# Feed-forward output offsets moved to the front of the sum, sums signalled by pairs of row tiles, and four of five node tiles finished inside the message loop

**Profile.** How to read it: one execution, slowest core, us unless ns; L and a number is a source line. 1 busy time by engine, 2 the same in 40 slices (tenths; PEclk the granted TensorE clock), 3 DMA queues, 4 the chain that set the end, 5 groups by cost and what they waited for, 6 DMA issues and landing times.

```text
span 1197.9 us, 16435 instructions
## 1 busy us (share of the span) xinstructions
PE 989.8 (83%) x5215; PEld 693.1 (58%) x5215; DVE 651.0 (54%) x1780; ACT 390.3 (33%) x595; POOL 23.2 (2%) x40
## 2 busy tenths in 40 slices
PE   2599898898887999799886687987686399999586
PEld 2588554454335767677655536765355277777365
DVE  6778798898647777640213863134862631111460
ACT  0000588676543344211200332116742221111011
POOL 5000000000000000000000000000000000000100
PEclk9999899899898999799897799987887699999778
DMA  8000000000000000011000000210000002222001
GB/s 259 19 1 1 1 1 1 1 1 2 1 1 1 1 1 1 2 53 61 27 1 1 0 1 27 62 53 1 1 1 0 1 27 62 61 61 66 4 18 39
DMA packets 13760, 27.53 MB, mean 23 GB/s; under 512 B 1540, under 2 KB 3808, under 8 KB 13320
## 3 DMA queue, kind: packets, MB, share of 16 engines
q1 hardware_dynamic: 13704, 26.78, 7.4%
HBM read 26.13 MB, written 0.64 MB: 22 GB/s over the span
## 4 chain that ended last, share of the span: by engine, by line
PE 70%; DVE 18%; ACT 5%; issue 4%; DMA 1%; DVEq 0%; SPq 0%; ACTq 0%
PE PS L1075 13%; PE PS L1049 13%; PE PS L966 6%; PE PS L793 5%; PE PS L855 4%; PE PS L1136 2%; PE PS L747 2%; PE PS L770 2%; PE PS L741 2%; PE PS L1251 2%; PE PS L955 2%; PE PS L904 2%; PE PS L836 1%; PE PS L892 1%; PE PS L1147 1%
## 5 line engine op out<-in xcount | busy, mean ns | idle before, releaser
L1049 PE MATMUL PS<-XT,wtile 128*128 128x500 f32 (+1 forms) x576 | 170.6, 441 | 0.8 <-ACT gateT_ids L718 0.8
L1075 PE MATMUL PS<-wtile,hid_all 128*125 128x256 f32 x720 | 167.7, 381 | 4.3 <-DVE hid_all L1747 3.7
L1049 PEld LDWEIGHTS PS<-XT,wtile 128*128 128x128 f32 x576 | 100.5, 197 | 74.1 <-issue 69.3
L1075 PEld LDWEIGHTS PS<-wtile,hid_all 128*125 128x125 f32 x720 | 129.7, 188 | 23.2 <-DVE big L1733 4.0
L558 ACT ACTIVATE hid_all<-PS,cols 128x625 f32<-128x625 f32 x72 | 56.2, 783 | 254.5 <-PE PS L1049 188.0
L1747 DVE TENSOR_TENSOR hid_all<-hid_all,big 128x625 f32<-128x625 f32 x48 | 38.8, 811 | 155.7 <-ACT hid_all L558 155.6
L966 PE MATMUL PS<-big 125*125 125x257 f32 x384 | 106.2, 387 | 0.0
L793 PE MATMUL PS<-hid_all 128*125 128x176 bf16 (+11 forms) x520 | 79.0, 299 | 8.2 <-DVE hid_all L1484 8.1
L793 PEld LDWEIGHTS PS<-hid_all 128*125 128x125 bf16 x520 | 66.4, 145 | 16.9 <-DVE hid_all L1484 9.5
L1587 DVE TENSOR_SCALAR big<-big,node_id 125x500 bf16<-125x500 f16 x248 | 67.9, 345 | 7.7 <-PE PS L855 6.8
L1447 DVE TENSOR_SCALAR hid_all<-node_iota,id 125x125 bf16<-125x125 f16 (+2 forms) x280 | 65.8, 311 | 8.8 <-PE PS L773 6.9
(11 more groups left out here) (388 smaller groups left out, 1506.5 us busy)
## 6 DMA issues: line engine op xcount, KB each, us to landing
wtile<-in_wffn SPq DMA_DIRECT2D x72, 256.0 KB, 2.5
rows<-in_rows SPq DMA_DIRECT2D x1, 1728.5 KB, 16.1
wmat<-in_wmat SPq DMA_DIRECT2D x1, 1483.0 KB, 14.1
rows<-in_rows SPq DMA_DIRECT2D x1, 1300.0 KB, 16.0
X<-in_x SPq DMA_DIRECT2D x1, 625.0 KB
out_x<-X SPq DMA_DIRECT2D x1, 625.0 KB
wout<-in_wout SPq DMA_DIRECT2D x1, 512.0 KB, 17.1
big<-in_idxrow SPq DMA_DIRECT2D x2, 156.2 KB
```

The costliest lines, as they stand in the source:

```text
L1049: ins = mm(wide(2 * (u % 2))[:, c0:c1, :], wtile[:, u, h * 128:h * 128 + 128], XT[:, h, c0 * P:c1 * P], start=(h == 0), stop=(h == 1 and n ...
L1075: ins = mm(yv(j), src[:, u % 2, j * P:j * P + P], wtile[:, u, 256:512], start=first and j % 2 == 0, stop=False, skip_group_check=True)
```

**Starting point.**

- time, median of 3 runs: 1198.88 us (1197.13 to 1199.36)
- profiled execution, time / span: 1199.65 / 1197.9 us
- busy share of the span: PE 83%, DVE 54%, ACT 33%, POOL 2%
- chain that ended last, by engine: PE 70%, DVE 18%, ACT 5%, issue 4%
- its largest lines: PE L1075 13%, PE L1049 13%, PE L966 6%
- mean granted clock: 0.910
- DVE after the last message matmul (ends 482.74 us): L1717 x5 0.93, L1718 0.19, L1720 x5 2.05, L1723 1.49, bn_stats L1358 x5 1.73 us
- VectorE work at the seam of two node tiles in the message loop: 0.84 to 2.43 us (score_weights)

**Task.**

```python
x = x + _L0_gnn_ref(_layernorm(x), src, dst, ...)   # messages of 20000 edges, softmax, segment_sum
x = x + _L0_ffn_ref(...)     # 32 experts, the best one of each node, relu(out)
x = x + _L1_gnn_ref(...)     # three GCN layers
x = x + _L1_ffn_ref(...)     # GAT routing, 4 experts, top 2
x = x + _L2_gnn_ref(...)     # 8 attention heads and an output head
x = x + _L2_ffn_ref(...)     # 8 experts, top 2
x = x + _L3_gnn_ref(...)     # GCN layer, then h @ W_lin + b_lin
x = x + _L3_ffn_ref(...)     # one dense feed-forward on selected nodes
...
    # every feed-forward, for each expert e with gate g:
    out = out + g[..., None] * (act(x @ W1[e] + b1[e]) @ W2[e] + b2[e])
```

**Modification.** Three things are done. The products of gates and `b2` become the first matmuls into `yv` (`bias`), directly ahead of the loop of hidden tiles; the last "down" then ends the sum, and signals after row tiles 1, 3 and 4, on which VectorE's additions wait one pair at a time (`row_summed`). The matmuls of the last GCN layer and of `wlin` signal in the same way; in the first of these VectorE does offset, relu, residual and `bn_stats` for each row tile, in the second `b_lin` is added to `X` before the wait. In the message stage `finish_nodes` does division, residual and `bn_stats` of one node tile; tiles 0 to 3 are done inside the loop, each one node tile late, and ScalarE gets a Sqrt on a constant ahead of the copies of the transposed counts. GpSimd's wait before `tri` goes to the last "down" of the third feed-forward.

```diff
@@ GpSimd
-            pool.wait_ge(S["y_ready"], 3)
+            pool.wait_ge(S["y_used"], FFN_BASE[3])
@@ ScalarE
+            s.activation(std[:, 0:1], ones_col[0:P, :], ACT.Sqrt)
             for g in range(7):
                 act.wait_ge(S["ct_psum"], g + 1)
@@ TensorE, ffn(n)
+                def bias():
+                    for j in range(J):
+                        lhs = gateT[0:E, j * P:j * P + P] if n < 3 else ones_row[:, 0:P]
+                        mm(yv(j), lhs, b2[0:E, n, :], start=j % 2 == 0, stop=False, skip_group_check=True)
+
-                def down(i, u, first):
+                def down(i, u, last):
                     for j in range(J):
                         ins = mm(yv(j), src[:, u % 2, j * P:j * P + P], wtile[:, u, 256:512],
-                                 start=first and j % 2 == 0, stop=False, skip_group_check=True)
+                                 start=False, stop=last, skip_group_check=True)
+                        if last and j in (1, 3):
+                            ins.then_inc(S["y_ready"], 1)
                     ins.then_inc(S["y_used"], 1)
@@
                     up_off(0, 0)
+                    bias()
                 elif n < 3:
                     up(0, 0, True)
                     up(0, 1, True)
                     gate_rows(n, 4 * n - 4)
+                    bias()
                 else:
                     up(0, 0, True)
+                    bias()
                 body(0, True, False)
...
                 body(T // 4 - 1, False, True)
-                for j in range(J):
-                    lhs = gateT[0:E, j * P:j * P + P] if n < 3 else ones_row[:, 0:P]
-                    ins = mm(yv(j), lhs, b2[0:E, n, :], start=False, stop=True, skip_group_check=True)
-                ins.then_inc(S["y_ready"], 1)
@@ TensorE, last GCN layer (and the same at wlin)
-                    ins.then_inc(S["last_psum"], 1)
+                        if j in (1, 3, 4):
+                            ins.then_inc(S["last_psum"], 1)
@@ VectorE
+            def finish_nodes(m):
+                count = [5 * m]
+                def made(ins):
+                    count[0] += 1
+                    ins.then_inc(S["node_step"], 1)
+                    dve.wait_ge(S["node_step"], count[0])
+                made(v.tensor_scalar(s5a[:, m:m + 1], PS[0:P, m, 256:257], 0.5, None, ALU.max))
+                made(v.reciprocal(s5a[:, m:m + 1], s5a[:, m:m + 1]))
+                made(v.scalar_tensor_tensor(out=XN[:, m, :], in0=PS[0:P, m, 0:D], scalar=s5a[:, m:m + 1],
+                                            in1=XN[:, m, :], op0=ALU.mult, op1=ALU.add))
+                made(v.tensor_tensor(X[:, m, :], X[:, m, :], XN[:, m, :], ALU.add))
+                made(v.bn_stats(stats[:, m, :], X[:, m, :]))
@@
                     messages(end, lambda q: usual_node_tiles(8 * end + q))
                     score_weights(2 * m + 1)
+                    if m > 0:
+                        dve.wait_ge(S["msg_used"], 8 * per * m + SEAM)
+                        finish_nodes(m - 1)
...
             dve.wait_ge(S["msg_used"], NT1)
-            (division, residual of all five node tiles)
+            finish_nodes(J - 1)
@@
-            def add_y():
+            def row_summed(n, j):
+                if j % 2 == 0:
+                    if j < 4:
+                        dve.wait_ge(S["y_ready"], 2 * n + j // 2 + 1)
+                    else:
+                        dve.wait_ge(S["y_used"], FFN_BASE[n] + FFN_TILES[n])
+
+            def add_y(summed):
                 for j in range(J):
+                    summed(j)
                     ins = v.tensor_tensor(X[:, j, :], X[:, j, :], yv(j), ALU.add)
@@ last GCN layer
-            dve.wait_ge(S["last_psum"], 1)
             for j in range(J):
-                ins = v.tensor_tensor(XN[:, j, :], yv(j), row("gcn_b2"), ALU.add)
+                dve.wait_ge(S["last_psum"], 1 + j // 2)
+                link(v.tensor_tensor(XN[:, j, :], yv(j), row("gcn_b2"), ALU.add))
+                link(v.scalar_tensor_tensor(out=X[:, j, :], in0=XN[:, j, :], scalar=0.0, in1=X[:, j, :], op0=ALU.max,
+                                            op1=ALU.add))
+                ins = v.bn_stats(stats[:, j, :], X[:, j, :])
             link(ins)
-            link(v.scalar_tensor_tensor(out=X[:], in0=XN[:], scalar=0.0, in1=X[:], op0=ALU.max, op1=ALU.add))
-            layernorm(3)
+            layernorm(3, J)
@@ after wlin
-            dve.wait_ge(S["last_psum"], 2)
-            add_y()
             link(v.tensor_tensor(X[:], X[:], mid_b(row("b_lin"), J), ALU.add))
+            add_y(lambda j: dve.wait_ge(S["last_psum"], 4 + j // 2))
```

More of the change, by code:

```diff
@@ L247, in last_b @@
             return ap.unsqueeze(2).to_broadcast([ap.shape[0], ap.shape[1], n])
-        names = """consts usual_ready usual_psum usual_known rest_step rest_onehot rest_used x_in idx_in table_in l0_in rest_in out_done
+        names = """consts node_step usual_ready usual_psum usual_known rest_step rest_onehot rest_used x_in idx_in table_in l0_in rest_in out_done
             vector_step pool_step hs16_set
@@ L1088, in body @@
                             up(i + 1, 0, False)
-                        down(i, u, first and u == 0)
+                        down(i, u, last and u == 3)
                 if n == 0:
@@ L1354, in split, with moments @@
                 link(v.tensor_tensor(parts[2], rest, parts[1], ALU.subtract))
-            def moments(src):
-                for j in range(J):
+            def moments(src, done=0):
+                for j in range(done, J):
                     ins = v.bn_stats(stats[:, j, :], src(j))
-                link(ins)
+                if done < J:
+                    link(ins)
                 for j in range(J):
@@ L1362, in moments, with normalize @@
                 link(ins)
-            def normalize(k):
-                moments(lambda j: X[:, j, :])
+            def normalize(k, done=0):
+                moments(lambda j: X[:, j, :], done)
                 v.tensor_scalar_add(veps[:], mv[:, :, 1], EPS).then_inc(S["var_ready"], 1)
@@ L1372, in normalize, with layernorm @@
                     ins.then_inc(S["ln_rows"], 1)
-            def layernorm(k):
-                normalize(k)
+            def layernorm(k, done=0):
+                normalize(k, done)
                 dve.wait_ge(S["xt_psum"], 2 * k + 2)
@@ L1714, in _ @@
                     messages(i, lambda q: range(J))
+                dve.wait_ge(S["msg_used"], NT1)
+                for m in range(J - 1):
+                    finish_nodes(m)
             dve.wait_ge(S["msg_used"], NT1)
[L1716 to L1723, removed]
+            finish_nodes(J - 1)
             def gate_rows(n, done):
@@ L1751, in gating @@
                     body(i, False)
-                dve.wait_ge(S["y_ready"], n + 1)
-            def add_y():
+            def row_summed(n, j):
[5 more added lines that the diff above has]
+            def add_y(summed):
                 for j in range(J):
+                    summed(j)
                     ins = v.tensor_tensor(X[:, j, :], X[:, j, :], yv(j), ALU.add)
@@ L1780, in top_two @@
                 link(v.tensor_tensor(gate[:, :, 0:E], sc, last_b(s5a[:], E), ALU.mult))
-            layernorm(1)
+            layernorm(1, J)
             v.memset(off16, 0.0)
@@ L1827, in _ @@
             centre(row("b_heads", 128))
-            dve.wait_ge(S["y_ready"], 1)
             for j in range(J):
+                row_summed(0, j)
                 ins = v.scalar_tensor_tensor(out=X[:, j, :], in0=yv(j), scalar=0.0, in1=X[:, j, :], op0=ALU.max,
@@ L1929, in _ @@
             gating(1)
-            add_y()
+            add_y(lambda j: row_summed(1, j))
             layernorm(4)
@@ L2037, in _ @@
             gating(2)
-            add_y()
+            add_y(lambda j: row_summed(2, j))
             layernorm(6)
-            dve.wait_ge(S["last_psum"], 2)
-            add_y()
             link(v.tensor_tensor(X[:], X[:], mid_b(row("b_lin"), J), ALU.add))
+            add_y(lambda j: dve.wait_ge(S["last_psum"], 4 + j // 2))
             layernorm(7)
@@ L2061, in _ @@
             link(v.tensor_tensor(X[:], X[:], XN[:], ALU.add))
-            dve.wait_ge(S["y_ready"], 4)
             for j in range(J):
+                row_summed(3, j)
                 ins = v.scalar_tensor_tensor(out=X[:, j, :], in0=yv(j), scalar=s5b[:, j:j + 1], in1=X[:, j, :],
```

**Effect.** Change in run time: -0.53%.

The changed kernel takes 1192.93 us (median of 9 runs, 1189.05 to 1195.93) against 1199.36 us of the kernel before in the same measurement: a ratio of 0.9947, 95% interval 0.9927 to 0.9968. It is faster, by 6.4 us, where 12.3 us were forecast; the time stands at the upper edge of the forecast's range, 1181 to 1193 us.

The account below looks back on a forecast made before the run. Hand-overs between layers, where TensorE idles, were taken as the cost: feed-forwards 5.7 us net, last GCN layer 3.7, wlin 2.9, message stage nothing. Sum 12.3 us, so 1186.5 us, range 1181 to 1193.

Parts of the forecast that it names:

- the message stage: Message loop and the gap behind it: counted as nothing, stalls of about 4 us against a shorter gap and clock credit.
- the price of the products of gates and `b2` in front of the hidden tiles: Front of each feed-forward: returning products charged 1.8 us in the first, 1.5 in second and third, 2.4 in the fourth.
- the ends: End of each feed-forward: 2.42 us of products leave, about 1.2 us of additions overlap, so about 3.6 us; first 3.3.
- The last GCN layer: Behind its matmuls: the 1.49 us pass and most additions and statistics go under the matmuls, worth 3.7 us.
- The stage behind `wlin`: Behind the wlin matmuls: the 1.49 us pass leaves and additions overlap, worth 2.9 us.
- the third end: End of the third feed-forward: VectorE's 1.67 us instruction ended with GpSimd's work, and that work moves only 2.4 us.
- the message loop: Seams of the loop: three VectorE blocks of about 1.65 us stall TensorE for about 4 us together.
- the way to lose: All four product groups at the lower clock, nearly 5 us each, seams 5 us: about 1202 us; slower given 0.03.
- the clock behind the message stage: Behind the message loop: gap shrinks from 3.0 to about 1.7 us; higher clock perhaps kept, 4 us, credited six tenths.

**Why the gain was half of the forecast.**

**The main cause.** The shorter hand-overs came about nearly as forecast, and the gain of 6.4 us is what was left of them after two steps of the forecast had turned out too cheap.

The first step is the message stage. The forecast counted it as nothing: 4 us of stalls for finishing node tiles inside the message loop, against 1.3 us of a shorter gap behind the loop and 2.4 us of credit for a TensorE clock kept high there. In the traces the loop became 6.3 us longer and 2.0 us came back behind it, so the stage lost 4.3 us. With the tiles finished behind the loop again the kernel took 1187.67 us instead of 1193.38 us (both with a GpSimd memset near the start moved out of VectorE's way, which left the time of the changed kernel where it was).

The second step is the price of the products of gates and `b2` in front of the hidden tiles. The forecast charged their own duration, as far as it stuck out of a gap, and put the clock behind them at nothing. Where they were contracted over 4 partitions or 1, the granted clock of the next 4 us was about 0.6 of full speed. With the products contracted over 32 partitions, the other rows being zeros, these drops were gone; the two stretches that hold them got 2.1 and 1.7 us shorter, and the kernel took 1187.67 us too; the other 2 us of that difference are not shown to come from the products.

The terms of the forecast against the traces of the kernel before and of the changed one, both with that memset moved (spans 1198.2 and 1192.6 us):

| stretch, by TensorE's matmuls | forecast, us | measured, us |
|---|---|---|
| first to last message matmul | +4.0 | +6.3 (113.0 to 119.3) |
| to the first matmul of the first feed-forward | -3.7 | -2.0 (17.5 to 15.5) |
| to its first down | +1.8 | +1.2 (8.8 to 10.0) |
| to the first matmul of the GCN | -3.3 | -3.5 (79.5 to 76.0) |
| to the last GCN products | 0 | -1.2 (43.8 to 42.6) |
| to the scores of the heads (GCN end, second feed-forward) | -5.8 | -3.7 (178.3 to 174.6) |
| to the products with `wlin` (third feed-forward) | -0.9 | +0.3 (319.9 to 320.2) |
| to the row of weights of the last layer | -2.9 | -2.7 (17.1 to 14.4) |
| to the last down of the fourth feed-forward | +2.4 | +3.4 (38.3 to 41.7) |
| to the end | -3.6 | -3.2 (12.2 to 9.0) |

With 0.5 us ahead of the first row the measured column sums to -5.6 us, the forecast one to -12.0 us (the forecast of 12.3 us dropped the 0.3 us that its message stage leaves). Of the 6.4 us between the two, 4.0 us are the message stage (2.3 in the loop, 1.7 behind it), 3.1 us the two rows with the products of the second and the fourth feed-forward, and 1.2 us the row of the third, where the cause is open; the other rows gave 1.9 us back. With the products over 32 partitions the two rows came to -5.8 us (172.5) and +1.7 us (40.0), as forecast and better.

- **Right: the ends.** Offset products out of the end, and row tiles added while the last matmuls run, were forecast at 3.3 to 3.6 us for an end; the first and the fourth gave 3.5 and 3.2 us. The last GCN layer was forecast at 3.7 us and gave 3.4 us (17.8 to 14.4 us from its products to the transposes behind it). The stage behind `wlin` was forecast at 2.9 and gave 2.7 us. The forecast that the third end is bound by GpSimd, and so moves 2.4 us only, held: VectorE's small instruction there took 2.76 us and ended with GpSimd's, 1110.53 and 1110.51 us, and TensorE idled 6.70 us at this place before and after.
- **Wrong in size: the message loop.** The forecast charged 4 us for three blocks of 1.65 us. A block took 1.8 us, TensorE's waits for VectorE rose by 4.8 us in all (from 3.5 to 8.3 us), and behind the longest wait, 2.78 us, TensorE's clock fell too: the same four matmul records took 1.92 instead of 1.04 us. The forecast charged the waits too low, and did not charge the lower clock behind one at all.
- **Wrong: what moving the products costs.** The forecast took a product that fills a gap at the price of the part that sticks out, 1.5 us, and the one without a gap at its own 2.4 us. It named a lower clock as the way to lose, but at the products themselves. They ran at full speed (2.42 us in each of the four places); the matmuls behind them did not, though TensorE never paused: the first down of the second feed-forward took 3.98 instead of 2.39 us. In front of the fourth feed-forward this made 3.4 us of 2.4.
- **Half right: the clock behind the message stage.** The gap there shrank to 1.6 us, as forecast, but whether the clock was kept changed from one execution to the next: the router's projection took 2.85 us in the profile of the changed kernel, and 4.41 us, as before, in the profile with the memset moved that the table uses. Of the four profiles with the change two show the short time (2.79 and 2.85 us) and two the long one. In the profile of the changed kernel the stretch behind the loop became 3.7 us shorter (17.7 to 14.0), as forecast, in the one of the table 2.0 us, so that what the table shows for this step is in part chance.
- **Not foreseen.** The first GCN product got its clock earlier (7.45 us before; after the change 6.27 us in the profile of the table and 4.6 us in the three others). In the last GCN layer it went the other way: the aggregation took 5.57 us in both profiles of the kernel before and 7.35 to 7.42 us in all four with the change, although TensorE had idled 6.70 us before the layer in either. In the first profile of the change the granted clock was still 0.50 from 1120.1 to 1122.5 us, when the aggregation had begun, and it was 1.00 from its start in the kernel before; why is open.
- **A false trail.** The profile of the changed kernel lost 4.2 us near its start, where a VectorE instruction stood 3.97 us beside a GpSimd memset instead of 0.29 us. With the memset moved away in both kernels they were 6.1 us apart, as against 6.4 us. So it belongs to the single execution that was profiled, and not to the change.

Not tried: both repairs together, and a later place for the products.

**What to carry to other kernels.**

Work that is moved into a loop "where the engine waits anyway" must be measured against the lead of the other engine at that very place; here the tail that it left was nearly hidden already (in the kernel before VectorE's 7.2 us ended at 489.99 us and ScalarE's copies at 490.35 us), so little could be gained, 0.5 us in the traces, and 6.3 us were lost. When matmuls are moved to the front of a dense stretch, look at the granted clock of the stretch behind them, not at their own duration; here, widening their contraction with rows of zeros left them at 2.42 us and kept the clock. And before a difference between two profiles is explained, see whether it lies in code that the change can reach.

**What was not expected of the hardware.**

- TensorE's granted clock was 0.96 to 1.00 during ten matmul records of 4 or 1 partitions that took 2.42 us, and 0.57 to 0.64 (a mean of 4 us, between the levels of 2.4 and 1.2 GHz) behind them, with no idle time between; behind 8 and 32 partitions it stayed at 1.00. The Trainium skill ("TensorE: Matmul & The Clock Gate", What's actually happening) says that the clock goes by how busy the engine has been, low behind idle time and high behind busy time. The traces here show a fall inside a stretch in which TensorE is busy 4.00 of 4.00 us, and the measurement decides.
- A VectorE instruction of 0.29 us stood for 3.97 us, until a GpSimd memset that had begun 0.66 us before it had ended; another of 0.17 us stood for 2.76 us, until GpSimd's instruction had ended. The Trainium skill ("SBUF — State Buffer", SBUF: two separate sides) says that VectorE, for some forms of its instructions, and GpSimd share a pair of ports, that whichever starts first has it for the whole instruction, and that the other is blocked. The trace agrees, with 19.05 + 3.97 = 23.02 us for the one and 18.39 + 4.48 = 22.87 us for the other. That this instruction was of such a form no run shows.
